# Projection of a spectral convolution: applied to the mixed spectrum instead of to the mode weights

## What was changed

The coefficients are loaded with their partitions ordered for mixing without the projection, and are split in fp16 parts directly, during the row transforms of the last image. The bound of the coefficients is found at the end of the last convolution and no longer contains the projection. The projection enters as the moving operand of the turn's matmuls, in place of the identity, and one more matmul per turn (`project`) gives the projected spectrum for the energies. In each turn the mixing matmuls now stand ahead of the `px` matmuls, and the energy of turn jg - 1 is summed behind the evacuations of turn jg, that of the last turn behind the loop.

```diff
+        projected = [of_bst1[:, 256 * e:256 * e + 256] for e in range(2)]
...
+        early_high = [a.bitcast(F16) for a in (conv_mem[:, 4096:4608], work[:, 8192:8704])]
+        def w_low(m):
+            return wmode[:, m, 0, :]
+        def w_high(m):
+            return wmode[:, (m - 2) % 16, 1, :]
...
+                    load_with = LOAD_WITH if b + 1 < B else (4, 5, 6, 7, 8, 9, 10, 11)
...
@@ tensor
                     if b == B - 1:
-                        if n == 13:
+                        if n == 0:
                             pe.wait_ge(S["bound_ready"], 1)
-                            mm(ps[0:1, 7, 128:256], small[:, 20:21], c("ident"), start=True, stop=True)
-                            mm(ps[:, 7, 256:384], c("one"), pabs, start=True, stop=True).then_inc(S["bound_done"], 1)
-                        elif n == 15:
+                            mm(ps[0:1, 7, 128:256], small[:, 20:21], c("ident"), start=True, stop=True).then_inc(S["bound_done"], 1)
+                        elif n == 1:
                             pe.wait_ge(S["bound_ready"], 2)
...
-            pe.wait_ge(S["bound_ready"], 3)
-            for m in range(16):
...
-                for n in range(8):
-                    last = mm(ps[:, 2 * (m % 3) + n // 4, 128 * (n % 4):128 * (n % 4 + 1)],
-                              coef[:, m // 2, 1024 * (m % 2) + 128 * n:1024 * (m % 2) + 128 * (n + 1)], projb, start=True, stop=True)
-                last.then_inc(S["prod_done"], 1)
+            def project(jg):
+                pe.wait_ge(S["y_act"], jg + 1)
+                pe.wait_ge(S["y_dve"], jg + 1)
+                mm(ps[:, 4 + jg % 2, 256:512].rearrange("p (v l x) -> p v l x", v=2, l=2), projb, Ysb[jg % 2][:, :, :, 0, :], start=True, stop=True).then_inc(S["proj_done"], 1)
...
-                        last = mm(ps[:, 6 + jg % 2, at:at + 128], src, c("ident"), start=True, stop=True)
+                        last = mm(ps[:, 6 + jg % 2, at:at + 128], src, projb, start=True, stop=True)
...
-                    pe.wait_ge(S["prod_low"], 16)
+                    pe.wait_ge(S["split_low"], 18)
...
                 if jg >= 1:
+                    project(jg - 1)
                     turn(jg - 1)
+            project(7)
             turn(7)
@@ scalar
+            def split_high(m):
+                if m == 0:
+                    act.wait_ge(S["bound_ready"], 3)
+                    act.wait_ge(S["conv_done"], B * NCH)
+                if m >= 2:
+                    act.wait_ge(S["split_low"], m - 1)
+                act.activation(early_high[m] if m < 2 else w_high(m), coef[:, m, :], ACT.Copy, scale=small[:, 24:25]).then_inc(S["split_high"], 1)
...
+                    if not more and n >= 3:
+                        split_high(n - 3)
...
+                    if not more and ig % 2 and ig < 6:
+                        split_high(13 + ig // 2)
...
             def to_t(jg):
+                act.wait_ge(S["proj_done"], jg + 1)
+                if jg >= 2:
+                    act.wait_ge(S["energy_done"], jg)
+                act.activation(projected[jg % 2], ps[:, 4 + jg % 2, 256:512], ACT.Copy).then_inc(S["proj_copied"], 1)
                 act.wait_ge(S["turned"], jg + 1)
@@ vector
+            def split_low(m):
+                dve.wait_ge(S["split_high"], m + 1)
+                v.scalar_tensor_tensor(w_low(m), coef[:, m, :], small[:, 24:25], early_high[m] if m < 2 else w_high(m),
+                                       ALU.mult, ALU.subtract).then_inc(S["split_low"], 1)
...
                     if not more and q >= 4:
                         coef_max(q - 4)
+                        if 12 <= q < 15:
+                            coef_max(q)
+                if not more:
+                    link(coef_max(15))
+                    v.tensor_reduce(small[:, 20:21], small[:, 32:48], AX.X, ALU.max).then_inc(S["bound_ready"], 1)
                 count_half(NEI - 1, 0)
...
-                    stats(1, b)
+                    stats(1, b, None, lambda: (split_low(0), split_low(1), split_low(2)))
...
-                    for m in range(12, 16):
-                        coef_max(m)
...
+                    for m in range(3, 13):
+                        split_low(m)
                     fix_dc()
                     for ig in range(8):
                         modes_low(ig)
+                        if ig in (2, 4, 6):
+                            split_low(12 + ig // 2)
+                    dve.wait_ge(S["split_low"], 16)
+                    for m in range(2):
+                        v.tensor_copy(w_high(m), early_high[m]).then_inc(S["split_low"], 1)
...
+            def spectrum_energy(jg):
+                dve.wait_ge(S["proj_copied"], jg + 1)
+                dve.wait_ge(S["px_done"], jg + 1)
...
```

More of the change, by code:

```diff
@@ L184, in build @@
         wtmp = work[:, 3072:3584]
[L185 to L191, removed]
+        projb = sb("projb", [P, P])[:, :]
+        coef = X[0][:, :, :, :].rearrange("p c r w -> p (c r w)").rearrange("p (m s) -> p m s", m=16)
+        wmode = coef.bitcast(F16).rearrange("p m (n s) -> p m n s", n=2)
+        early_high = [a.bitcast(F16) for a in (conv_mem[:, 4096:4608], work[:, 8192:8704])]
[3 more added lines that the diff above has]
+            return wmode[:, (m - 2) % 16, 1, :]
         A = work[:, 0:4096].rearrange("p (h s c) -> p h s c", h=2, c=C)
@@ L223, in build @@
         x1_dram = nc.dram_tensor("x1_dram", (B - 1, K, C, 2, W), F32).ap()
-        names = ("param_in const_in box_in proj_in setup_dve setup_pe bound_ready bound_done prod_done prod_high prod_low chain achain "
+        names = ("param_in const_in box_in proj_in setup_dve setup_pe bound_ready bound_done split_high split_low proj_done proj_copied chain achain "
                  "sums_ready sums_done std_ready norm_ready "
@@ L314, in _ @@
                     chunk(b, q)
-                    g = LOAD_WITH.index(q) if q in LOAD_WITH else -1
+                    load_with = LOAD_WITH if b + 1 < B else (4, 5, 6, 7, 8, 9, 10, 11)
+                    g = load_with.index(q) if q in load_with else -1
                     if g == 0 and b >= 1:
@@ L320, in _ @@
                     elif g >= 0:
-                        sp.dma_start(coef[:, g, :], coeff[g]).then_inc(x_in[0][g], 16)
+                        sp.dma_start(coef[:, 2 * g:2 * g + 2, :], coeff[g].rearrange("p (a s) -> p a s", a=2)).then_inc(x_in[0][g], 16)
                 if b + 1 < B:
@@ L474, in _ @@
                 pe.wait_ge(S["xb_dve"], jg + 1)
+                if jg >= 2:
+                    pe.wait_ge(S["y_act"], jg - 1)
+                    pe.wait_ge(S["y_dve"], jg - 1)
+                for ig in range(8):
+                    o = ps[:, 2 * (jg % 2) + ig // 4, 128 * (ig % 4):128 * (ig % 4 + 1)]
+                    for a in range(2):
+                        n = 2 * jg + a
+                        w16 = [part(2 * ig + n // 8)[:, 128 * (n % 8):128 * (n % 8 + 1)] for part in (w_high, w_low)]
+                        x16 = [Xb[jg % 2][:, part, ig, a, :, :, :].rearrange("p b q s -> p (b q s)") for part in range(2)]
+                        mm(o, w16[0], x16[0], start=a == 0, stop=False)
+                        mm(o, w16[0], x16[1], start=False, stop=False)
+                        last = mm(o, w16[1], x16[0], start=False, stop=a == 1)
+                last.then_inc(S["mix_done"], 1)
                 if jg == 0:
@@ L822, in _ @@
                 if jg >= 2:
-                    pool.wait_ge(S["mix_done"], jg - 1)
+                    pool.wait_ge(S["px_done"], jg - 1)
                 for q in range(2):
@@ L941, in coef_max @@
                     dve.wait_ge(x_in[0][m // 2], 16 + x_count(2))
-                v.tensor_reduce(small[:, 32 + m:33 + m], coef[:, m // 2, 1024 * (m % 2):1024 * (m % 2) + 1024], AX.X, ALU.max,
-                                apply_absolute_value=True)
+                return v.tensor_reduce(small[:, 32 + m:33 + m], coef[:, m, :], AX.X, ALU.max, apply_absolute_value=True)
+            def split_low(m):
+                dve.wait_ge(S["split_high"], m + 1)
+                v.scalar_tensor_tensor(w_low(m), coef[:, m, :], small[:, 24:25], early_high[m] if m < 2 else w_high(m),
+                                       ALU.mult, ALU.subtract).then_inc(S["split_low"], 1)
             for b in range(B):
@@ L972, in _ @@
                         coef_max(q - 4)
+                        if 12 <= q < 15:
[3 more added lines that the diff above has]
+                    v.tensor_reduce(small[:, 20:21], small[:, 32:48], AX.X, ALU.max).then_inc(S["bound_ready"], 1)
                 count_half(NEI - 1, 0)
+                if not more:
+                    dve.wait_ge(S["bound_done"], 1)
+                    v.tensor_reduce(small[0:1, 21:22], ps[0:1, 7, 128:256], AX.X, ALU.max).then_inc(S["bound_ready"], 1)
                 link(count_half(NEI - 1, 1))
+                if not more:
+                    dve.wait_ge(S["bound_done"], 2)
```

(58 more changed lines are left out.)

## The computation

```python
def _L1_conv_ref(x, coeff_real, coeff_imag, proj):
    Wc = einsum('or,rijc->oijc', proj, coeff_real) + 1j * einsum('or,rijc->oijc', proj, coeff_imag)
    x_ft = rfftn(x, axes=(-2, -1))
    out_modes = einsum('bcij,oijc->boij', x_ft[:, :, :32, :32], Wc)
    out_ft = zeros(...).at[:, :, :32, :32].set(out_modes)
    return irfftn(out_ft, s=(H, W), axes=(-2, -1))

x = x + _L0_conv_ref(_gn(x), weight, bias)       # 3x3 convolution
x = x + _L1_conv_ref(_gn(x), coeff_real, coeff_imag, proj)
x = x + _L2_conv_ref(_gn(x))                     # 17x17 box filter
x = x + _L3_conv_ref(_gn(x))                     # three-level wavelet pyramid
```

## Where the time went without the edit

| | us |
|---|---|
| median of 3 runs | 1153.28 |
| lowest, highest | 1153.12, 1155.81 |
| profiled execution, its own time | 1155.95 |
| span of the profile | 1154.1 |
| PE busy | 1043.7 (90%) |
| DVE busy | 948.1 (82%) |
| ACT busy | 620.7 (54%) |
| POOL busy | 316.8 (27%) |

### Profiler output for the unedited kernel

How to read it: one execution, slowest core, us unless ns; L and a number is a source line. 1 busy time by engine, 2 the same in 40 slices (tenths; PEclk the granted TensorE clock), 3 DMA queues, 4 the chain that set the end, 5 groups by cost and what they waited for, 6 DMA issues and landing times. The chain is left out here.

```text
span 1154.1 us, 28531 instructions
## 1 busy us (share of the span) xinstructions
PE 1043.7 (90%) x11572; PEld 945.4 (82%) x11572; DVE 948.1 (82%) x2134; ACT 620.7 (54%) x1263; POOL 316.8 (27%) x212
## 2 busy tenths in 40 slices
PE   0699999999999999999896999899989999899675
PEld 0699999999999989999885888787768777787553
DVE  7488858878687858975777688999999999999985
ACT  5323362325423452213544677677876777777665
POOL 0244014420344024321030444333322323232000
PEclk9999999999999999999999999999998999999999
DMA  9664088516863297400004200003443344441244
GB/s 385 248 250 152 1 346 314 213 41 253 312 231 119 93 370 256 155 1 1 1 2 188 104 1 2 1 1 111 147 147 95 138 139 143 147 147 74 109 183 183
DMA packets 27454, 167.43 MB, mean 145 GB/s; under 512 B 3168, under 2 KB 3296, under 8 KB 11872
## 3 DMA queue, kind: packets, MB, share of 16 engines
q1 hardware_dynamic: 23904, 141.04, 33.5%
q10 hardware_dynamic: 3456, 25.17, 5.3%
HBM read 107.47 MB, written 58.72 MB: 144 GB/s over the span
## 5 line engine op out<-in xcount | busy, mean ns | idle before, releaser
L379 PE MATMUL ps<-Whi,conv_mem 128*128 128x128 f16 x2048 | 345.2, 220 | 9.0 <-DVE conv_mem L936 6.7
L380 PE MATMUL ps<-Wlo,conv_mem 128*128 128x128 f16 x2048 | 345.1, 220 | 0.0
L381 PE MATMUL ps<-Whi,conv_mem 128*128 128x128 f16 x2048 | 345.1, 220 | 0.0
L834 POOL TENSOR_TENSOR conv_mem<-x,conv_mem 128x512 f16<-128x512 f32 x128 | 148.4, 1160 | 312.5 <-ACT conv_mem L725 312.4
L379 PEld LDWEIGHTS ps<-Whi,conv_mem 128*128 128x128 f16 x2048 | 201.2, 98 | 9.6 <-DVE conv_mem L936 6.8
L381 PEld LDWEIGHTS ps<-Whi,conv_mem 128*128 128x128 f16 x2048 | 201.2, 98 | 0.0
L380 PEld LDWEIGHTS ps<-Wlo,conv_mem 128*128 128x128 f16 x2048 | 201.2, 98 | 0.0
L523 PE MATMUL ps<-cst,work 128*128 128x256 f32 x512 | 138.7, 395 | 0.0
L814 POOL TENSOR_TENSOR conv_mem<-conv_mem 128x1161 f16<-128x1161 f32 x31 | 71.9, 2320 | 235.6 <-ACT conv_mem L637 197.2
L535 PE MATMUL ps<-boxm,conv_mem 128*128 128x256 f16 x1024 | 134.3, 275 | 0.0
L953 DVE SCALAR_TENSOR_TENSOR x<-ps,small,x 128x1024 f32<-128x1024 f32 x64 | 82.2, 1284 | 57.0 <-PE ps L381 56.8
(11 more groups left out here) (214 smaller groups left out, 1948.8 us busy)
## 6 DMA issues: line engine op xcount, KB each, us to landing
x<-x_pairs SPq DMA_DIRECT2D x32, 1024.0 KB, 6.6
out<-x SPq DMA_DIRECT2D x32, 1024.0 KB, 4.8
x_dram<-x ACTq DMA_DIRECT2D x24, 1024.0 KB, 7.7
x<-x_dram SPq DMA_DIRECT2D x24, 1024.0 KB, 6.4
conv_mem<-x_blocks SPq DMA_DIRECT2D x32, 580.5 KB, 3.8
work<-x_blocks SPq DMA_DIRECT2D x32, 580.5 KB, 3.8
x<-coeff SPq DMA_DIRECT2D x8, 1024.0 KB, 7.4
cst<-const SPq DMA_DIRECT2D x1, 1282.0 KB, 22.0
```

Of the source, the lines that this page charges most:

```text
L379: mm(o, xh, Whi[:, d, :], start=d == 0, stop=False)
L380: mm(o, xh, Wlo[:, d, :], start=False, stop=False)
L381: last = mm(o, xl, Whi[:, d, :], start=False, stop=d == 3)
L834: gp.tensor_tensor(xlo[n % 4].rearrange("p r w -> p (r w)"), X[1 - n // C % 2][:, n % C, :, :].rearrange("p r w -> p (r w)"), xhi[n % 4].r ...
```

## A guess before measuring

The prediction took TensorE's 32.3 us projection stretch to be on the path to the end, since everything behind waits for the mixing. 32.3 - 5 - 7 - 5 - 3 - 1 = 11 us less gave 1142 us, range 1132 to 1151.

## Measured

Change in run time: -1.6%.

The changed kernel takes 1134.86 us, the median of three runs (1134.04 to 1136.84), against 1153.28. The ratio is 0.9837, 95% interval 0.9808 to 0.9866: 18.4 us less.

A forecast was written before the change was run, and what follows sets the result against it.

The forecast's parts named there:

- 32.3 us removed: Between the last image's modes and the mixing loop: TensorE's projection stretch leaves the path to the end, 32.3 us less.
- 5 us of wait for the bound of the coefficients: After the first row group: TensorE waits for four more DVE maxima of 1.2 us, estimated 5 us more.
- 1 us of clock: New idle stretches of TensorE may lower its clock, 1 us more.
- 4 us on rows and modes: End of row transforms and modes: the 16 splits make ACT and DVE wait for each other, 4 us more.
- 3 us of expansion: Behind the modes: their expansion, which the projection used to hide, now shows, 3 us more.
- 5 us in the mixing loop: Mixing loop: after its evacuations DVE waits 0.6 us for ACT's copy in each of 8 turns, 5 us more.
- 3 us behind the last turn: Behind the mixing loop's last turn: the energy waits for projection, copy and the turn before, 3 us more.
- The way to 1157 us: Row transforms cannot hide the splits; 13 at 1.3 us (17 us) come behind the modes, making the kernel 1157 us.

## Looking back

### Why the prediction was right, and which term was mis-sized

The main cause of the gain: the stage between the last image's modes and the mixing, 32.3 us, left the path to the end. Its two halves, the 128 projection matmuls on TensorE and the 16 splits of the coefficients on ACT and DVE, both had to go. With the 16 splits alone put back behind the modes the kernel takes 1157.7 us, with 128 unread matmuls alone put back 1156.6 us, and the kernel before took 1154.9 us on that chip. Neither half gained anything by itself, because the stage was a pipeline: TensorE needed 29.5 us for the projection (543.8 to 573.3), and DVE, behind ACT, needed 20.7 us for the splits, to which its expansion of the modes (3.95 us) and two copies (0.77 us) are added where they stand alone. With the splits put back TensorE still waits 26.4 us at this place, with the matmuls put back it works 28.6 us there. The 5.9 or 3.7 us that one half saves are taken back by the rest of the change, above all by row transforms that are over 5 us longer. Hiding the splits beside the row transforms works, since in the kernel before ACT was busy only 1.7 to 2.5 of each 6 us there, and DVE, behind the first 6 us, 0.5 to 3.8.

The forecast was 1142 us, 11 us less; measured were 1134.9 us, 18.4 less, inside the range of 1132 to 1151 and on the right side. The traces size its terms.

1. **32.3 us removed.** Right: the stretch from the first projection matmul to the mixing loop is gone.
2. **5 us of wait for the bound of the coefficients, 1 us of clock.** Close: the row transforms are 5.5 us longer. The wait is 4.0 us of it, and the group of row matmuls behind it ran at the lower clock and took 3.7 us, where a group takes 1.8. I had laid the wait to four late maxima; with them left out the wait was still 2.4 us and the box stage came 2.7 us earlier, so they are about half of this cost.
3. **4 us on rows and modes from ACT and DVE holding each other up, 3 us of expansion.** The sum was near (7 put, 6.3 measured), the shares were not. The mode matmuls took 8.3 instead of 7.3 us. TensorE's wait for splits, copies and expansion behind them was 5.3 us, and the first mixing turn then ran at the lower clock.
4. **5 us in the mixing loop, from a DVE that waits for ACT's copy of the projected spectrum.** This step failed. I had read the loop as set by DVE, and had not added up TensorE's turn. It is 2.7 us of mixing, 1.8 of the `px` matmuls (they bring the input spectrum into the energies), and 0.9 of turning, 5.4 in all, so it was TensorE that set the 5.44 us of before. The added projection matmul (0.43 us) makes 5.82, and in that loop TensorE had no idle time; with the matmul left out the turn is 5.39. DVE waited 0.22 us a turn for the copy, and TensorE's turn covered it. Five steady turns cost 1.9 us more, and the turns ahead of them are 1.6 us shorter, 1.0 us of it up to the first mixed result, ahead of which the `px` matmuls of 1.8 us no longer stand. The loop up to its last result was 0.3 us longer, not 5.
5. **3 us behind the last turn.** Measured 2.0: from the last mixing to the box stage it is 13.9 us against 11.9.

So 11.8 us came back ahead of the mixing loop, for 13 forecast, and 2.3 us in and behind it, for 8 forecast (the changed execution also reached the row transforms 0.3 us earlier). Of the 7.1 us between 1142 and 1134.9, 5.7 are the cost that the loop and its tail did not have, and 1.2 the cost missing ahead of them. The way to 1157 us that I named, 13 splits behind the modes, did not come about. Behind DVE's statistics ACT waited at most 0.33 us for a split of DVE's, and only five splits and two copies ran beside and behind the mode matmuls.

The clock is in several of these numbers. Behind the 5.3 us wait the first turn's 48 mixing matmuls start 0.107 us apart, and take 5.1 us; later turns take 2.7 us, 0.056 us apart. The Trainium skill ("TensorE: Matmul & The Clock Gate", section "Wait — 56ns, not 53.3ns?") states 106.7 ns and 55.6 ns between 128-column matmuls at the two clocks, and the trace agrees. With 128 unread matmuls in the gap the first mixing ran at the full clock and the loop was 2.4 us shorter. Not all of this is a cost of the change: in the kernel before TensorE idled 2.5 us ahead of the loop, and its first 48 mixing matmuls took 4.3 us.

### What to carry to other kernels

Where a stage is a pipeline of several engines, work out what each of them needs alone before crediting one engine's removal with the stage: here DVE's splits were 20.7 of 32.3 us, and left in place they took, with what stood around them, more than the whole gain. A step taken off TensorE pays only if the other engines' share finds a place too, such as a stretch in which they wait for TensorE's matmuls. In a loop of several engines add up each engine's turn, TensorE's too, before pricing a new wait: the engine with the longest turn pays for added work, and the others absorb theirs as long as their own turn stays shorter. Here DVE had 0.22 us left.

### What the runs showed of the hardware

A DVE operation with two SBUF inputs was held by POOL's copies. The square of the projected spectrum (128x256 fp32, both inputs in SBUF) took 0.42 us where POOL was idle and 1.14 us where POOL's copies ran; DVE's own fp16 expansion copies took 1.17 instead of 0.42 us beside POOL's. The square in two turns of the changed kernel, beside POOL's copies and without them:

```profile
591.45 1.14 DVE L1087 TENSOR_TENSOR conv_mem<-bst 128x256 f32<-128x256 f32 x1
...
597.27 0.42 DVE L1087 TENSOR_TENSOR conv_mem<-bst 128x256 f32<-128x256 f32 x1
```

POOL's copies are now released behind the `px` matmuls, 1.8 us later in the turn, and so fall on the square; DVE's turn grew by 0.7 us without more work. The Trainium skill ("SBUF — State Buffer", section "SBUF: two separate sides") states that a pair of ports is shared by GpSimd and such VectorE operations as an exclusive lock for a whole instruction; these rows agree. It cost no time that the traces show, since DVE's turn still fits into TensorE's 5.82 us.
